# An attention layer and a quantised feed-forward layer on 8 cores: weight pieces summed earlier, the attention output transposed by DMA, the first groups reordered

## The chip, the cores and the metric

One Trainium2 chip, 8 cores. Every core runs the same program on its own half of one of four sequences and nothing passes between cores. A core has a matrix engine (TensorE, PE in the rows), a vector engine (VectorE, DVE), an activation engine (ScalarE, ACT), a general one (GpSimd, POOL) and a sequencer for transfers (SyncE, SP). All of them issue DMAs, which run on the core's 16 DMA engines. The metric is the device time in microseconds of the slowest core.

## The reference, cut to what matters

```python
xn = _layernorm(x)                                   # x: 4 x 4096 x 1024
q = xn @ Wq.T + bq;  k = xn @ Wk.T + bk;  v = xn @ Wv.T + bv
q = q * t + rotate_every_two(q) * t                  # k likewise
attn = softmax(q @ k.T / sqrt(512)) @ v              # 4096 keys, 1024 features
h  = layernorm(xn, gamma, beta)
xq = clip(round(h * 127 / rowmax|h|), -128, 127)
wq = clip(round(w / mean|w|), -1, 1)                 # one mean for each of w1, w2
h  = gelu(xq @ wq(w1).T * scales + b1)               # 4096 hidden
out = quant(h) @ wq(w2).T * scales + b2
return x + attn + out
```

The mean of |w| over all of w1 and w2 has to be known before the first weight can be quantised, so both weights (2 x 16 MB) are read twice.

## The kernel before

A core has 2048 query rows (16 tiles of 128) and 4096 key rows (8 groups of 512 rows, so 32 tiles).

**First stage.** Each of the 32 row tiles is loaded to one of eight buffers `x`, gets its mean and variance on VectorE (`row_stats`), is normalised to bf16 on ScalarE (`apply`; two of the first four tiles on VectorE) and is transposed into `xnT`: 20 tiles on TensorE (`xn_transposes`, evicted by ScalarE in `xnT_evict`), 12 by DMA from SyncE (`transpose_x`). A *unit* is 8 matmuls of 128x128 by 128x512 (`product`): one eighth of the keys or queries of one group. There are 96 units, keys of 8 groups and queries of 4 (the own half); VectorE evicts each, times its rotary table `tab` (`key_evict`). Tables of numbers (`STATS`, `NORM_AT`, `APPLY_AT`, `TRANS_AT`) say after which unit each step stands in its engine's program. Every engine runs its program strictly in order, and waits on semaphores.

**Attention tiles.** For query tile i = 0 to 15, `front(i, c)` makes eight chunks of 512 scores (8 matmuls each) in four PSUM banks; VectorE evicts each with its maximum (`score_evict`), then makes the row maximum (`row_max`); ScalarE makes the eight exponentials (`exp`, L1020), SyncE transposes each chunk by DMA (`transpose`, L383, `pt<-pr`), and `second(i, c)` multiplies the chunk with the normalised rows. ScalarE evicts the result to `ob` (`out_evict`, L1033), TensorE transposes it (`out_transposes`, L608), VectorE copies it to `obT` (L923), and `out_product` (L619, 16 matmuls) multiplies it with Wv. TensorE's order in tile i: `front(i+1, 0..3)`, with the output's transposes of tile i-1 after chunk 1; then `second(i, 0)`, `out_product(i-1)`, and from there `front(i+1, c+4)` and `second(i, c+1)` in turn; at last `second(i, 4..7)`.

Between these, 64 pieces (128x1024 fp32, 512 KB each) of w1 and w2 are loaded by GpSimd through a ring of four buffers `wst` and summed by absolute value, in tiles 0 to 5, 13 to a full tile: even pieces on ScalarE (L1052), odd ones on VectorE (L869). Then the 64 pieces are loaded again, quantised by three VectorE instructions (L874, L879, L884) and spilled as fp8 (L465), in tiles 6 to 13, about one after each chunk; L884 waits until the spill before last has left its buffer.

**Feed-forward tiles.** Tiles 16 to 31 use the same frame with quantised weights in place of keys and rows: `front` is w1 (`hidden_evict`, `gelu`), `second` is w2, and both halves of the output stand in the two banks `OB`. w1 is loaded back while the last scores are made (L472), as the keys' memory comes free.

Of the kernel before, what the change touches and what calls it, by code (L numbers as in the profile page):

```python
# [10 lines left out]
F32 = mybir.dt.float32  # L11
# [49 lines left out]
BASE = tuple(sum(16 if g < 4 else 8 for g in POS[:p]) for p in range(9))  # L61
UNITS = [(p, s) for p in range(8) for s in range(BASE[p + 1] - BASE[p])]


STATS = {13: (4,), 14: (5,), 15: (6, 7), 16: (8,), 17: (9,), 18: (10,), 19: (11,), 24: (12,), 25: (13,), 26: (14,), 27: (15,),
# [5 lines left out]
NORM_AT = {20: 4, 28: 5, 39: 6, 49: 7, 63: 8, 73: 9}  # L71
APPLY_AT = {22: (8,), 23: (9,), 24: (10,), 25: (11,), 30: (12,), 31: (13,), 32: (14,), 33: (15,),
# [4 lines left out]
TRANS_AT = {15: (4, 5, 6, 7), 26: (8,), 28: (9,), 34: (12,), 37: (13,), 48: (16,), 51: (17,), 58: (20,), 61: (21,),  # L77
# [4 lines left out]
ABS_STEP = (1, 1, 2, 2, 2, 2, 2, 1)  # L82
QUANT_STEP = {6: (0, 0, 1, 1, 1, 1, 1, 1), 7: (1, 1, 1, 1, 1, 2, 1, 1), 8: (1, 1, 1, 1, 1, 2, 1, 1)}
# [6 lines left out]
def applied(n):  # L90
    return n + 1 if n < 2 else n - 1


def build_nc():
# [29 lines left out]
    with contextlib.ExitStack() as es:  # L124
# [24 lines left out]
        with contextlib.ExitStack() as es_a:  # L149
# [3 lines left out]
            sb(es_a, "wk_pad", [128, 2048], BF16)  # L153
# [38 lines left out]
        FB, OB, VB = pb[0:4], pb[4:6], pb[6:8]  # L192

# [22 lines left out]
        a_tab = [sem(f"a_table_loaded{i}") for i in range(4)]  # L216
        a_warm = sem("a_sqrt_input_set")
# [5 lines left out]
        a_xnv = sem("a_xn_made_dve")  # L223
        a_trx = sem("a_xn_transposed")
        a_xt = [sem(f"a_xn_transposed_by_dma{i}") for i in range(2)]
# [44 lines left out]
        p_otr = sem("p_attention_out_transposed")  # L270
        p_ot = sem("p_attention_outT_evicted")
# [15 lines left out]
        def abs_chunks(i, c):  # L287
            if not 1 <= i <= 5:
                return []
            k0 = 13 * (i - 1) + sum(ABS_STEP[:c])  # L290
            return [k for k in range(k0, k0 + ABS_STEP[c]) if k < 64]

        def quant_step(i):
            return QUANT_STEP.get(i, (1,) * 8) if 6 <= i <= 13 else (0,) * 8

        def quant_chunks(i, c):
            k0 = sum(sum(quant_step(j)) for j in range(6, i)) + sum(quant_step(i)[:c])
            return range(k0, k0 + quant_step(i)[c])

        with nc.Block("layer") as blk:  # L300
            @blk.sync
            def _(e):
                def load_x(n):
                    t = tile_at(n)
                    if 10 <= n < 12:
                        e.wait_ge(a_xnv, n - 9)
                    elif 8 <= n:
                        e.wait_ge(a_xn, applied(n - 8))
                    e.dma_start(out=x[n % 8][:], in_=d["x_keys"][t * 128:(t + 1) * 128, :]).then_inc(a_x[n % 8], 16)

                def load_tab(p, b):
                    if p:
                        e.wait_ge(a_ev, BASE[p] - 8 + 2 * b + 2)
# [8 lines left out]
                def transpose_x(n):  # L322
                    p, t = n // 4, tile_at(n)
                    e.wait_ge(a_xn, applied(n))
                    e.wait_ge(a_mm, BASE[p - 1])
# [11 lines left out]
                for pi in range(8):  # L337
                    load_wq(pi)
                for n in range(4, 12):
                    load_x(n)  # L340
                for b in range(4):
                    load_tab(1, b)
                for n in range(12, 20):
                    load_x(n)
                transpose_x(10)
                transpose_x(11)
                for b in range(4):
                    load_tab(2, b)
                for n in range(20, 24):
                    load_x(n)  # L350
                transpose_x(14)
                transpose_x(15)
                for b in range(4):
                    load_tab(3, b)
                for n in range(24, 28):
                    load_x(n)
# [10 lines left out]

# [809 lines left out]
```

## Time and profile before

| what | us |
|---|---|
| median of 3 runs (lowest, highest) | 1330.76 (1242.11, 1340.33) |
| the profiled execution | 1234.93 |
| its span, core 6 | 1233.2 |
| PE busy in the span | 1149.2 |
| DVE, ACT, POOL busy | 689.4, 416.3, 307.4 |
| chain that ended last | PE 68%, DMA 14%, DVE 6%, issue 5% |

The span is the time from the first to the last instruction of the slowest core. A matmul of 512 columns shows as 380 ns because its end is modelled; what counts is the distance between starts, which the chain of waits gives. A line of the timeline has in brackets how long the engine was idle and what ended that. The granted clock (PEclk) is the mean share of full speed that TensorE was granted in a stretch.

### The profile page before, as it was taken

What the parts mean: (1) busy time and instruction counts of PE and PEld (TensorE: products, weight loads), DVE (VectorE), ACT (ScalarE), POOL (GpSimd) and SP (SyncE); (2) the same over time, 40 slices, a digit from 0 to 9 for tenths busy, and PEclk for the clock granted to TensorE, in tenths of its full rate; (3) what the DMA queues carried; (4) which work ended last, traced back from release to release, by engine and by line L of the source; (5) the groups of instructions that cost most, each with busy time, mean ns of one, the idle gap of its engine ahead of it and who ended that gap; (6) DMA issues with size and microseconds to landing.
All of it is one profiled execution on the core that took longest, in us unless ns stands there. A gap on an engine that the chain in (4) does not pass through costs nothing.

```text
span 1233.2 us, 18293 instructions; the slowest of 8 cores (1207.8 to 1233.2 us)
## 1 busy us (share of the span) xinstructions
PE 1149.2 (93%) x5410; PEld 523.8 (42%) x5410; DVE 689.4 (56%) x1386; ACT 416.3 (34%) x705; POOL 307.4 (25%) x373
## 2 busy tenths in 40 slices
PE   4799999899989989979999988799999999999998
PEld 2344444344434434434444433344444444444443
DVE  3567664244434457667777633356655565666662
ACT  2224230234444222222222222344444445544441
POOL 3300001312212112222323241133322332233310
PEclk9989999999999999989999998999999999999999
DMA  9949624969999978999899696934444454455543
GB/s 291 324 124 258 190 83 115 236 140 259 253 233 258 244 162 218 201 193 228 224 214 211 173 222 133 229 96 124 116 116 133 112 150 128 120 123 118 116 118 96
DMA packets 222865, 218.33 MB, mean 177 GB/s; under 512 B 176544, under 2 KB 176544, under 8 KB 222768
## 3 DMA queue, kind: packets, MB, share of 16 engines
q1 hardware_dynamic: 188016, 94.42, 35.9%
q0 software_dynamic: 34464, 121.69, 35.6%
q10 hardware_dynamic: 288, 1.05, 0.3%
q8 instruction: 45, 0.74, 0.3%
q14 instruction: 52, 0.43, 0.1%
HBM read 146.84 MB, written 29.36 MB: 143 GB/s over the span
## 4 chain that ended last, share of the span: by engine, by line
PE 68%; DMA 14%; DVE 6%; issue 5%; ACT 3%; SPq 2%; DVEq 0%; POOL 0%; ACTq 0%; POOLq 0%
PE pb L580 26%; PE pb L573 25%; PE pb L531 13%; DMA stg<-w_c 6%; PE pb L619 2%; DMA w1q_sp<-stg 2%; SPq L383 2%; ACT pr L1020 2%; DMA tin<-stg 1%; DMA w2q_sp<-stg 1%; DVE fb L792 1%; DVE stg L879 1%; DVE stg L874 1%; DMA pt<-pr 1%; DMA stg<-x_keys 1%
## 5 line engine op out<-in xcount | busy, mean ns | idle before, releaser
L580 PE MATMUL pb<-big,pt 128*128 128x512 bf16 (+1 forms) x2048 | 472.3, 382 | 16.7 <-DMA pt<-pr 14.9
L573 PE MATMUL pb<-big,tin 128*128 128x512 bf16 (+1 forms) x2048 | 478.7, 384 | 1.6 <-DMA tin<-stg 1.6
L580 PEld LDWEIGHTS pb<-big,pt 128*128 128x128 bf16 x2048 | 200.8, 98 | 263.2 <-issue 25.1
L573 PEld LDWEIGHTS pb<-big,tin 128*128 128x128 bf16 x2048 | 202.4, 99 | 247.0 <-issue 15.2
L1020 ACT ACTIVATE pr<-fb,st 128x512 bf16<-128x512 f32 x128 | 90.5, 708 | 258.3 <-DVE st L800 248.6
L814 DVE SCALAR_TENSOR_TENSOR fb<-pb,st,big 128x512 f32<-128x512 f32 x128 | 95.7, 749 | 122.6 <-PE pb L573 119.7
L792 DVE TENSOR_SCALAR_CACHE_REDUCE fb<-pb 128x512 f32<-128x512 f32 x128 | 87.7, 686 | 109.8 <-PE pb L573 98.7
L439 POOL DMA_DIRECT2D stg<-w_c x128 | 68.5, 536 | 308.1 <-DVE stg L879 135.5
L1044 ACT ACTIVATE fb<-fb 128x512 f32<-128x512 f32 x128 | 80.2, 628 | 175.6 <-DVE fb L814 174.1
L531 PE MATMUL pb<-xnT,wk 128*128 128x512 bf16 x512 | 115.9, 387 | 2.5 <-ACT xnT L984 2.5
L1039 ACT ACTIVATE pr<-fb,st 128x512 f16<-128x512 f32 x128 | 92.0, 800 | 28.3 <-DVE st L836 28.3
L823 DVE TENSOR_REDUCE mx<-fb 128x1 f32<-128x512 f32 x128 | 86.8, 678 | 18.9 <-ACT fb L1044 17.4
L477 POOL TENSOR_TENSOR stg<-stg 128x1024 f32<-128x1024 f32 x16 | 37.6, 2351 | 174.3 <-ACT stg L1058 172.4
L531 PEld LDWEIGHTS pb<-xnT,wk 128*128 128x128 bf16 x512 | 50.5, 99 | 64.3 <-issue 7.9
L682 DVE SCALAR_TENSOR_TENSOR big<-pb,bk,tab 128x512 bf16<-128x512 f32 x64 | 47.7, 745 | 53.2 <-PE pb L531 53.2
L1052 ACT ACTIVATE stg<-stg 128x1024 bf16<-128x1024 f32 x32 | 33.8, 1055 | 100.9 <-DMA stg<-w_c 100.6
L619 PE MATMUL pb<-wv,obT 128*128 128x512 bf16 x256 | 59.5, 387 | 8.4 <-DVE obT L923 8.4
L842 DVE TENSOR_SCALAR pr<-pr 128x512 bf16<-128x512 f16 x128 | 37.4, 304 | 47.8 <-ACT pr L1039 47.7
L884 DVE TENSOR_SCALAR stg<-stg 128x1024 fp8e4<-128x1024 bf16 x64 | 44.4, 694 | 34.5 <-DMA w1q_sp<-stg 15.8
L869 DVE TENSOR_REDUCE wsum<-stg 128x1 f32<-128x1024 f32 x32 | 38.9, 1217 | 43.3 <-DMA stg<-w_c 43.3
L531 PE MATMUL pb<-xnT,big 128*128 128x512 bf16 x256 | 56.9, 379 | 0.0
L879 DVE TENSOR_SCALAR stg<-stg 128x1024 bf16<-128x1024 f32 x64 | 44.4, 694 | 12.2 <-DVE stg L874 12.1
(84 smaller groups left out, 702.1 us busy)
## 6 DMA issues: line engine op xcount, KB each, us to landing
stg<-w_c POOLq DMA_DIRECT2D x128, 512.0 KB, 6.5
x<-x_keys SPq DMA_DIRECT2D x30, 512.0 KB, 6.2
tab<-rope_c SPq DMA_DIRECT2D x32, 256.0 KB, 4.1
partial<-xr SPq DMA_DIRECT2D x16, 512.0 KB, 5.8
stg<-x_keys POOLq DMA_DIRECT2D x16, 512.0 KB, 5.9
xr<-partial POOLq DMA_DIRECT2D x16, 512.0 KB, 4.0
big<-x_keys POOLq DMA_DIRECT2D x16, 512.0 KB, 5.1
out<-xr SPq DMA_DIRECT2D x15, 512.0 KB, 2.8
```

The source lines that it names most:

```text
L439: e.dma_start(out=wst[u % 4], in_=src).then_inc(p_ws[u % 4], 16)
L531: mm = e.matmul(PB[u % 6][:], w[:, pi * 1024 + dj * 128:pi * 1024 + (dj + 1) * 128], xnT[p % 2][:, dj * 512:(dj + 1) * 512], start=(dj == ...
L573: mm = e.matmul(FB[k % 4][:], tin[t % 2][:, j * 128:(j + 1) * 128], (big0[:, c * 4096 + j * 512:c * 4096 + (j + 1) * 512] if t < 16 else w ...
L580: return e.matmul(OB[h][:], pt[:, c * 512 + s * 128:c * 512 + (s + 1) * 128], (big1[:, c * 4096 + s * 1024 + h * 512:c * 4096 + s * 1024 + ...
L619: mm = e.matmul(VB[h][:], obT[:, j * 128:(j + 1) * 128], wv[:, j * 1024 + h * 512:j * 1024 + (h + 1) * 512], start=(j == 0), stop=(j == 7))
L792: e.tensor_scalar(out=fb[:, c * 512:(c + 1) * 512], in0=FB[k % 4][:], scalar1=1.0, scalar2=-3.0e38, op0=ALU.mult, op1=ALU.max, accum_out=m ...
L814: e.scalar_tensor_tensor(out=fb[:, c * 512:(c + 1) * 512], in0=FB[k % 4][:], scalar=stc(RQ + t - 16), in1=b1s[c], op0=ALU.mult, op1=ALU.ad ...
L823: e.reduce_max(mx8[:, c:c + 1], fb[:, c * 512:(c + 1) * 512], axis=AX.X, apply_absolute_value=True).then_inc(p_hm, 1)
L879: e.tensor_scalar(out=wob, in0=wst[u % 4], scalar1=-MAGIC32, scalar2=-1.0, op0=ALU.add, op1=ALU.max).then_inc(p_q2, 1)
L1020: e.activation(out=pr[:, c * 512:(c + 1) * 512], in_=fb[:, c * 512:(c + 1) * 512], func=AF.Exp, scale=SCORE_SCALE, bias=stc(EB + t % 2), a ...
L1039: e.activation(out=prh[:, c * 512:(c + 1) * 512], in_=fb[:, c * 512:(c + 1) * 512], func=AF.Identity, scale=stc(SX2 + t % 2), bias=stc(MAG ...
L1044: e.activation(out=fb[:, c * 512:(c + 1) * 512], in_=fb[:, c * 512:(c + 1) * 512], func=AF.Gelu).then_inc(p_ge, 1)
```

## The change

In the first stage the units have another order: the first three key units are computed in two halves of 256 columns, the first as soon as two row tiles are transposed; then come queries and keys of groups 0 and 1 in fours, and row tiles 4 to 7 are loaded ahead of the last six pieces of Wq. The second group's rotary tables are loaded by GpSimd. 24 of the 64 weight pieces are loaded by ScalarE's queue and summed by ScalarE in the first stage, ten through a pad buffer and 14 through it and `x0` to `x3`. ScalarE runs one exponential before the attention tiles. In the tiles the 40 other pieces are summed (4 in tile 0, 9 in each of tiles 1 to 4; ScalarE's share after all exponentials), and eight pieces a tile are quantised in tiles 5 to 12, two at chunk 4, one each at 5 and 6, four after chunk 7. `out_transposes` and VectorE's copy go; SyncE transposes `ob` to `obT` by two DMAs behind the tile's eight. `out_product` stands after `second(i, 1)`. In feed-forward tiles 17, 19, ... 31 the output stands in the banks `VB`.

```diff
+UNITS = (key_units(0) + query_units(0, 0, 4) + key_units(1, 0, 4) + query_units(0, 4, 8) + key_units(1, 4, 8) + query_units(1)
+         + key_units(2) + key_units(3) + query_units(3) + key_units(4) + key_units(5) + query_units(5)
+         + key_units(6) + key_units(7))
...
+EARLY = 24
+EARLY_LOAD = [28 + 4 * m for m in range(10)] + [69 + (3 * m) // 2 for m in range(14)]
+EARLY_SUM = [31 + 4 * m for m in range(10)] + [74 + (3 * m) // 2 for m in range(14)]
+ABS_TILE = (4, 9, 9, 9, 9)
+ABS_SLOT = {4: 1, 5: 1, 6: 1, 7: 2}
+QUANT_TILES = range(5, 13)
+QUANT_SLOT = {4: 2, 5: 1, 6: 1, 7: 4}
...
                     for c in range(8):
                         transpose(i, c)
+                    if 1 <= i <= 16:
+                        t = i - 1
+                        e.wait_ge(p_oa, 2 * t + 2)
+                        if t:
+                            e.wait_ge(p_wvm, 2 * t)
+                        for h in range(2):
+                            e.dma_start_transpose(
+                                out=obT[:, h * 512:(h + 1) * 512].rearrange("p (s q) -> p s q", s=4),
+                                in_=ob[:, h * 512:(h + 1) * 512]).then_inc(p_obt, 16)
...
+                for i in QUANT_TILES:
+                    k0 = 8 * (i - 5)
+                    for k in range(k0, k0 + 4):
+                        load_piece(quant_load(k))
+                    for k in range(k0, k0 + 8):
+                        if k + 4 < k0 + 8:
+                            load_piece(quant_load(k + 4))
+                        spill_piece(k)
...
-                for n in range(4):
-                    xn_transposes(n)
-                for u in range(96):
-                    product(u)
+                xn_transposes(0)
+                xn_transposes(1)
+                e.wait_ge(a_xnT, 2)
+                product(0, slice(0, 256))
+                product(1, slice(0, 256))
+                xn_transposes(2)
+                xn_transposes(3)
+                product(2, slice(0, 256))
+                e.wait_ge(a_xnT, 4)
+                for u in range(3):
+                    product(u, slice(256, 512)).then_inc(a_mm, 1)
...
-                def out_transposes(t):
...
                 def out_product(t):
-                    e.wait_ge(p_ot, t + 1)
+                    e.wait_ge(p_obt, 32 * (t + 1))
...
                     for c in range(8):
                         second(i, c)
-                        if c == 0 and 1 <= i <= 16:
+                        if c == 1 and 1 <= i <= 16:
                             out_product(i - 1)
...
-                e.wait_ge(p_od, 30)
+                e.wait_ge(p_od, 28)
```

TensorE's program in one attention tile, from `front(i+1, 0)` (L573 and L665 are `front`, L580 and L672 `second`, L619 and L705 `out_product`). Before:

```order
L573 MATMUL pb<-big,tin 128x512 x16
L608 MATMUL pb<-identb,ob 128x128 x8
L573 MATMUL pb<-big,tin 128x512 x16
L580 MATMUL pb<-big,pt 128x512 x8
L619 MATMUL pb<-wv,obT 128x512 x16
L573 MATMUL pb<-big,tin 128x512 x8
```

Now:

```order
L665 MATMUL pb<-big,tin 128x512 x32
L672 MATMUL pb<-big,pt 128x512 x8
L665 MATMUL pb<-big,tin 128x512 x8
L672 MATMUL pb<-big,pt 128x512 x8
L705 MATMUL pb<-wv,obT 128x512 x16
L665 MATMUL pb<-big,tin 128x512 x8
```

The eight transposes are gone, and the product with Wv stands 16 matmuls later, so 88 full matmuls lie between the last chunk of a tile's scores and it.

SyncE's program in the same tile. Before:

```order
L374 DMA tin<-q_sp 128x1024
L383 DMA_TRANSPOSE pt<-pr 128x4x128 x8
L409 DMA partial<-xr 128x1024
L374 DMA tin<-q_sp 128x1024
L383 DMA_TRANSPOSE pt<-pr 128x4x128 x8
```

Now:

```order
L409 DMA tin<-q_sp 128x1024
L418 DMA_TRANSPOSE pt<-pr 128x4x128 x8
L435 DMA_TRANSPOSE obT<-ob 128x4x128 x2
L453 DMA partial<-xr 128x1024
L409 DMA tin<-q_sp 128x1024
```

The two new transposes stand behind all eight of the tile, and ahead of the store of the partial output.

TensorE's program in the first groups (L531 and L614 are units, L545 and L628 the transposes of row tiles; `wk` in a row stands for the keys' weights, `big` in a unit's row for the queries'). Before, from the first unit on:

```order
L531 MATMUL pb<-xnT,wk 128x512 x64
L531 MATMUL pb<-xnT,big 128x512 x64
L545 MATMUL pb<-identb,big 128x128 x32
L531 MATMUL pb<-xnT,wk 128x512 x64
L531 MATMUL pb<-xnT,big 128x512 x24
```

Now, from the fourth unit on:

```order
L614 MATMUL pb<-xnT,wk 128x512 x40
L614 MATMUL pb<-xnT,big 128x512 x16
L628 MATMUL pb<-identb,big 128x128 x16
L614 MATMUL pb<-xnT,big 128x512 x16
L628 MATMUL pb<-identb,big 128x128 x16
L614 MATMUL pb<-xnT,wk 128x512 x32
L614 MATMUL pb<-xnT,big 128x512 x32
L614 MATMUL pb<-xnT,wk 128x512 x32
L614 MATMUL pb<-xnT,big 128x512 x40
```

The transposes of row tiles 4 to 7 moved from behind unit 15 to behind units 9 and 11; keys of group 1 now end at unit 23, and group 2 starts at unit 32 as before.

## Rows read from the trace of the kernel before

**Rows 1.** Page, part 1: busy us, share of the span, instructions.

```profile
PE 1149.2 (93%) x5410; PEld 523.8 (42%) x5410; DVE 689.4 (56%) x1386; ACT 416.3 (34%) x705; POOL 307.4 (25%) x373
```

**Rows 2.** Windows, core 6: us, busy of each engine, PEclk, DMA share, GB/s.

```profile
25.00:50.00 25.00, 25.00 (x118) 11.29 (x117) 11.80 (x17) 0.00 (x0) 12.66 (x14) 1.00 1.01 340
...
255.50:700.00 444.50, 417.39 (x1971) 190.48 (x1970) 265.55 (x520) 124.66 (x296) 107.16 (x187) 0.98 0.94 219
700.00:827.40 127.40, 109.38 (x487) 47.72 (x486) 46.86 (x105) 42.40 (x74) 35.50 (x43) 0.91 0.76 171
827.40:1214.00 386.60, 386.60 (x1793) 175.15 (x1790) 238.96 (x490) 183.25 (x254) 117.94 (x81) 1.00 0.49 123
```

**Rows 3.** Waits of PE: us in total, times, longest.

```profile
PE pb L608 <- ACT ob L1033: 25.9, 9, 7.9
PE pb L580 <- DMA pt<-pr: 14.9, 6, 4.3
PE pb L580 <- DVE xr L847: 1.8, 1, 1.8
```

**Rows 4.** Timeline of PE, first stage: start, us, instruction, in brackets idle and releaser.

```profile
22.01 15.38 PE L531 MATMUL pb<-xnT,wk 128*128 128x512 bf16 x64 [1.25 <-ACT xnT L984]
64.85 16.13 PE L531 MATMUL pb<-xnT,wk 128*128 128x512 bf16 x64 [1.25 <-ACT xnT L984]
95.53 5.34 PE L531 MATMUL pb<-xnT,wk 128*128 128x512 bf16 x24
```

**Rows 5.** Timeline of ACT: the rows of group 2; the start of the tiles.

```profile
79.25 4.64 ACT L975 ACTIVATE big<-x,st 128x1024 bf16<-128x1024 f32 x4 [0.54 <-DVE st L708]
225.91 1.28 ACT L1020 ACT_TABLE_LOAD   x1 [31.41 <-DVE st L800]
```

**Rows 6.** Tile xnT on SP, 87.3 to 91: the last two transposes of group 2.

```profile
L327 SPq DMA_TRANSPOSE xnT<-big x2: 1260/1429/1598, 87.4 to 89.0; - x2
DMA to landing us min/median/max: 5.5/5.6/5.8
```

**Rows 7.** Timeline of PE, attention tiles.

```profile
297.56 0.69 PE L608 MATMUL pb<-identb,ob 128*128 128x128 bf16 x8 [2.65 <-ACT ob L1033]
298.05 5.25 PE L573 MATMUL pb<-big,tin 128*128 128x512 bf16 x16
...
699.32 7.07 PE L580 MATMUL pb<-big,pt 128*128 128x512 bf16 x32
709.68 0.61 PE L608 MATMUL pb<-identb,ob 128*128 128x128 bf16 x8
710.13 3.62 PE L573 MATMUL pb<-big,tin 128*128 128x512 bf16 x16
...
803.22 5.24 PE L619 MATMUL pb<-wv,obT 128*128 128x512 bf16 x16 [8.45 <-DVE obT L923]
```

**Rows 8.** Timeline of SP: start, us, instruction, for tiles 12, 14 and 16.

```profile
636.41 11.56 SPq L383 DMA_TRANSPOSE pt<-pr  x8
...
702.05 26.64 SPq L383 DMA_TRANSPOSE pt<-pr  x8
...
783.03 17.99 SPq L383 DMA_TRANSPOSE pt<-pr  x8
```

**Rows 9.** Tile pt on SP: last transposes of tiles 11 and 12 (612:617, 644:650).

```profile
DMA to landing us min/median/max: 6.0/6.3/7.1
...
DMA to landing us min/median/max: 5.5/7.2/8.4
```

**Rows 10.** The same for tile 6 (440:445), a tile with few loads.

```profile
DMA to landing us min/median/max: 2.4/2.8/3.1
```

**Rows 11.** The same for tile 8 (508:512).

```profile
DMA to landing us min/median/max: 11.2/12.1/12.6
```

**Rows 12.** DMA view, 825 to 840: eight transposes alone; queue q1's share.

```profile
q1 hardware_dynamic: 4352, 1.05, 36.0%
...
pt<-pr SPq DMA_TRANSPOSE x8, 2.4
```

More of the change, by code:

```diff
@@ L90, in applied @@
 def applied(n):
-    return n + 1 if n < 2 else n - 1
+    return n + 1 if n < 3 else n
 def build_nc():
@@ L216, in build_nc @@
         a_tab = [sem(f"a_table_loaded{i}") for i in range(4)]
+        a_tab1 = [sem(f"a_second_table_loaded{i}") for i in range(4)]
         a_warm = sem("a_sqrt_input_set")
@@ new lines, in _ @@
+                for pi in range(4):
+                    cast_wq(pi)
+                second_tab(0)
+                second_tab(1)
+                for pi in range(4, 8):
+                    cast_wq(pi)
+                for b in range(2):
+                    second_tab(2 + b)
+                    spill_q(0, b)
+                for b in range(2, 4):
+                    spill_q(0, b)
+                for o in range(1, 4):
+                    for b in range(4):
+                        spill_q(o, b)
@@ L443, in _ @@
                 e.wait_ge(a_mm, 96)
-                for u in range(4):
-                    stage(u)
                 e.dma_start(out=bb[:], in_=d["bv_bc"]).then_inc(p_bb, 16)
@@ L517, in _, with product @@
             def _(e):
-                def product(u):
-                    p, s = UNITS[u]
-                    pi, own = s % 8, s >= 8
+                def product(u, part=slice(0, 512)):
+                    p, own, pi = UNITS[u]
                     if u >= 6:
@@ L990, in _, with early_slot, early_turn, early_load @@
                 e.activation(out=stc(WARM + 1), in_=stc(WARM), func=AF.Sqrt)
+                def early_slot(k):
+                    return 4 if k < 10 else (k - 10) % 5
+                def early_turn(k):
+                    return sum(early_slot(j) == early_slot(k) for j in range(k + 1))
+                def early_load(k):
+                    if early_turn(k) > 1:
+                        e.wait_ge(p_abA, max(j for j in range(k) if early_slot(j) == early_slot(k)) + 1)
+                    elif k >= 10:
+                        e.wait_ge(a_xn, applied(27))
+                    e.dma_start(out=early[early_slot(k)][:], in_=wsrc(k)).then_inc(a_es[early_slot(k)], 16)
+                def early_sum(k):
+                    piece = early[early_slot(k)]
+                    e.wait_ge(a_es[early_slot(k)], 16 * early_turn(k))
+                    e.activation(out=piece[:], in_=piece[:], func=AF.Abs, accum_out=wsum[:, k:k + 1]).then_inc(p_abA, 1)
                 norm_sqrt(0)
```

313 lines of the change are left out of this document (171 added, 142 removed).

## The prediction

> **What bounds the kernel now.** First the page's busy shares [rows 1]: TensorE is busy 93% of the span, no other engine over 56%. Then the windows [rows 2], to see which part of that is bare work: from 827.4 to 1214 TensorE is never idle at a granted clock of 1.00, and 14 tiles of 128 matmuls take 386.6 us, so a full matmul costs 386.6 / 1792 = 0.2157 us. That half is at its floor. From 255.5 to 700 (attention tiles 1 to 13) it is idle 444.5 - 417.4 = 27.1 us, loses 2% of 444.5 = 8.9 us to the clock, and spends 13 x 0.45 us = 5.9 on the output's transposes (709.68 to 710.13, [rows 7]): 41.9 us over the bare products, 3.2 a tile. From 700 to 827.4 (tiles 14 to 16) the same sum is 18.0 + 11.5 + 1.4 = 30.9 us. The waits [rows 3] name the causes: 25.9 us for `ob`, since the exponentials ahead of it on ScalarE come late when VectorE or ScalarE stand waiting for weight pieces; 14.9 us for chunks transposed by DMA. In the first stage TensorE waits between groups 0 and 1: the units of group 0 could end at 22.01 + 128 x 0.2157 = 49.6, and group 1 starts at 64.85, 15.2 us later [rows 4].
>
> **How an attention tile runs in the new order.** Call F the end of a tile's last chunk of scores. In tile 14, F = 699.32 [rows 7] and SyncE starts the chunk transposes at 702.05 [rows 8], F + 2.7; this one had no late exponential. Eight take 11.56 us in tile 12 [rows 8], 1.4 each. The two of `ob` are next on SyncE: the second begins at F + 2.7 + 11.6 + 1.4 = F + 15.7. It lands L later. TensorE reaches `out_product` after 88 matmuls, F + 19.0, and everything behind it on TensorE waits: the rest of the next scores, and so the next row maximum. The wait is therefore L - 3.3 us, and comes again in every tile. `ob` itself is ready earlier (before, TensorE read it at F + 10.4 in tile 14 with no wait, [rows 7]), so SyncE's queue, not ScalarE, decides.
>
> L by rows: 2.8 us where few loads run [rows 10], 6.3 and 7.2 in the quantising tiles 11 and 12 [rows 9], 12.1 in tile 8 [rows 11]. In the new quantising tiles VectorE handles four pieces right after the row maximum, and GpSimd issues the next tile's four loads (2 MB) behind the last spill, which by an estimate from the order is F + 11 to F + 15, just when the two transposes go out. I take 6.3, the nearest row: a wait of 3.0. After a wait of 2.65 us 16 matmuls took 5.25 us instead of 3.62 [rows 7], the granted clock having fallen to its lower level: 1.6 more. So 4.6 us in each of tiles 5 to 12, 36.8.
>
> **The sum, against the profiled execution of 1234.93 us.**
>
> 1. Start and group 1. Halved units can start when two of four tiles are transposed: between 0 and 5.2 us (three units); I take 3.6, since the weights' casts also have to arrive. The chain from statistics to `xnT` starts after unit 7 instead of 13, with four units over it instead of two, and hands rows 4 and 5 on before 6 and 7: it saves between 3.5 and 15.2 of the 15.2 us; I take 5, because VectorE, ScalarE and the loads of x are the same. Together -8.6.
> 2. Group 2. From the first `apply` at 79.25 [rows 5] to the last transpose's landing, 89.0 + 5.6 = 94.6 [rows 6], is 15.3 us, and group 2 begins at 95.53 [rows 4], 0.9 to spare. The batch's factors now come after unit 25 instead of 21, group 2 still at unit 32: 4 x 8 x 0.2157 = 6.9 us less room. A new wait of 6.0, and 1.6 of clock: +7.6 (0 if the transposes land in 2.8 and find an empty queue).
> 3. The 24 early sums cost nothing where they are: ScalarE is busy 34% of the span [rows 1] and TensorE does not read them. Their loads share the DMA engines with the row transposes; group 3's have more room than group 2's. If that cover fails, it is item 2 again for one group, 8 us.
> 4. ScalarE's exponential ahead of the tiles takes the table load of 1.28 us [rows 5] out of the first wait for `pt` (4.3 us, [rows 3]): -1.3.
> 5. Tiles 1 to 13. Gone: the 41.9 us, all of it; nine pieces a tile instead of 13, then quantising behind the row maximum, let the exponentials start at F + 1.8. New: tiles 5 to 12, 36.8; tiles 1 to 4 with fewer loads lie between 0 (L = 2.8) and 4.6, and I take 2 each, nearer to the quiet row, with ScalarE's last piece perhaps a little late: 8; tile 13, with no weight traffic, arrives at F + 18.5 and waits 0. Together 44.8: +2.9. VectorE's copy of `obT` (0.7 us a tile) is gone but lay beside other work. GpSimd issues the same eight loads and spills in a quantising tile, only later in it.
> 6. Tiles 14 to 16. In tile 14 the transposes took 26.64 us [rows 8], beside w1's return. With the product waiting for the two behind them, that is between 0 and about 24 us of new wait. Only the first five w1 chunks are asked for by then: 3.75 MB at 340 GB/s [rows 2] is 11.0 us, ten transposes at 0.68 (36.0% of 15 us by eight, [rows 12]) 6.8, so they arrive at F + 2.7 + 17.8 + 2.8 = F + 23.3: 4.3, with the clock 5.9. The rows, gamma and beta (2 MB) have been loaded a tile earlier. Tile 15 like a quantising tile, 4.6. Tile 16: the product with Wv waited for VectorE's copy until 803.22 [rows 7]; now it waits for SyncE, whose eight end at 783.03 + 17.99 [rows 8], so 801.0 + 1.4 + 2.8 = 805.2, but 16 matmuls (3.5) are done before: 1.5 better than the 10.4 (8.45 and clock). 5.9 + 4.6 + 9 = 19.5 against 30.9: -11.4.
> 7. The end. The last tile no longer waits for its bank: -1.8 [rows 3]. The other feed-forward tiles are at their floor: 0.
>
> Sum: -8.6 + 7.6 - 1.3 + 2.9 - 11.4 - 1.8 = -12.6, so **1222 us**, 1.0% under the profiled execution.
>
> **Rivals.**
>
> *The transposes arrive in time.* While the tile's eight are in flight (F + 3 to F + 14) the new order issues hardly any weight load, and the old tiles, from which my L comes, issued one after each chunk. If L stays at or under 3.3, item 5's 44.8 us go: 1178. If they halve, 1200. For it: tile 6 [rows 10]. Against it: the four loads that go out together at the wrong moment, and a DMA share that was 0.94 over these tiles [rows 2]. The Trainium skill (Advanced Engine Details and Errata, X-Bar Transpose (TRN2)) holds that transposing DMAs are as fast as regular ones; by that a transpose of 128 KB would occupy the engines about 0.4 us (an estimate), and this rival would be the likeliest. The trace does not agree: 0.68 us each, alone [rows 12].
>
> *The transposes arrive very late, and the kernel gets slower.* Place: `out_product` in tiles 5 to 12. If the four spills and four loads queue as in tile 8 (L = 12.1, [rows 11]), the wait is 8.8 + 1.6 = 10.4, 5.8 more in eight tiles: 1222 + 46 = 1269. It decides from L = 11 on (37 us over eight tiles). For it: two more transposes a tile on engines at 0.94. Against it: eight loads a tile where tile 8 of the old order may have had more in flight at once, and no late VectorE. The Trainium skill (VectorE: DVE Perf Modes, The three transpose paths) gives 390 ns for a 128x128 block on TensorE and 1309 ns by DMA, and its rules send such blocks to TensorE; taken one after another on the path, 16 tiles of eight would cost 118 us more, an estimate of about 1340. The rows disagree on both sides: a block cost TensorE 0.45 / 8 us [rows 7], and two DMAs of four blocks issue in 2.8.
>
> *Group 2 does not wait,* because the row transposes find a shorter queue: item 2 goes, 1215.
>
> *The change does not do what it says*: VectorE, four pieces in a row with two spill buffers, holds the next tile's evictions back past F + 15.5, and the old lateness stays beside the new wait. It gives the second rival's price, and I count it there.
>
> **How the numbers follow.** Forecast 0.46; first rival 0.34 (half of it in full); second 0.15; third 0.05. A measurement here can tell about 2% from no change. Faster by over 2% (below 1210) is the first rival, 0.34; within 2% the forecast and the third, 0.51; slower 0.15. The forecast's own range is 1205 to 1245; with the rivals it is 1180 to 1262, like for like with the profiled execution. The median of the runs shown is 1330.76, 1.078 times that execution, though the kernel is the same in all; 1222 x 1.078 = 1317. Since a timing may come out at either level, the upper end is 1320.
>
> **What would show each step.** A wait PE <- DMA `obT<-ob` of about 3 us in each of tiles 5 to 12, near 0 in tile 13, 4 in tile 14, and no wait for `ob`; landings of 6 us there (under 3.3: first rival; over 11: second). A PE wait of 6 us for `xnT` at unit 32, and group 1 starting 9 us earlier relative to the units done. The exponentials at F + 1.8 in all quantising tiles. The last gap gone. If SyncE needs much less than 11 us for eight transposes, or the clock stays up after waits of 3 us, the tile sum is wrong in my disfavour.

## The result: 7.6% slower, by two new waits

| what | before | changed |
|---|---|---|
| median of 4 runs each, us | 1286.43 | 1331.36 |
| the profiled execution | 1234.93 | 1325.40 |
| span of its slowest core | 1233.2 | 1323.8 |
| first stage ends (first score matmul) | 210.50 | 242.46 |
| from there to the end | 1022.7 | 1081.3 |

The ratio is 1.0759, 95% interval 1.0592 to 1.0925. Forecast were 1222 us and a range of 1180 to 1320; like for like with the profiled execution the range ended at 1262, and 1325 lies 63 us above it. In some executions the cores of one die are granted a lower clock and the time is up to 135 us longer, and these are left out of every ratio here, though not of the medians, so that a ratio says more than two medians. The kernel before has one run more here than ahead of the prediction, which moves its median. The profiled cores are two different ones, core 6 before and core 2 now.

The page of the changed kernel, parts 1 and 4, answers to [rows 1]. TensorE's share fell from 93% to 87%, and DMA landings (18%) and SyncE's queue (SPq 14%) stand on the chain that ended last:

```profile
PE 1158.1 (87%) x5306; PEld 521.6 (39%) x5306; DVE 670.8 (51%) x1357; ACT 429.7 (32%) x731; POOL 292.1 (22%) x353
...
PE 58%; DMA 18%; SPq 14%; issue 4%; ACT 2%; DVE 2%; POOL 1%; ACTq 0%; DVEq 0%; POOLq 0%
```

Waits of PE (us in total, times, longest), against [rows 3]:

```profile
PE pb L705 <- DMA obT<-ob: 97.7, 16, 16.8
PE pb L614 <- DMA xnT<-big: 26.0, 2, 14.5
PE pb L628 <- ACT big L1053: 19.0, 3, 14.1
PE pb L672 <- DMA pt<-pr: 9.7, 5, 3.7
PE pb L614 <- ACT xnT L1062: 8.7, 3, 6.1
```

The 25.9 us of waits for `ob` are gone, as is the last gap of 1.8. In their place TensorE waits 97.7 us for the attention output's transposes, in all 16 tiles, and in the first stage 34.7 us for `xnT` where the units waited 2.5 before. The 19.0 us for the first normalised rows (`big`) are not new: the kernel before has 19.6 there.

**In the tiles.** Timeline of PE, the product with Wv of tiles 10, 13 and 14, each row with the wait ahead of it:

```profile
649.10 6.21 PE L705 MATMUL pb<-wv,obT 128*128 128x512 bf16 x16 [6.54 <-DMA obT<-ob]
...
770.43 5.29 PE L705 MATMUL pb<-wv,obT 128*128 128x512 bf16 x16 [8.85 <-DMA obT<-ob]
...
820.14 6.03 PE L705 MATMUL pb<-wv,obT 128*128 128x512 bf16 x16 [16.79 <-DMA obT<-ob]
```

Sixteen matmuls took 5.2 to 6.3 us after a wait of 2.6 us or more instead of 3.6, part of that time at the lower level of the clock: over 383.85 to 389.15, behind a wait of 2.63 us, the granted clock was 0.68. The view of the tile `obT` on SyncE over 470 to 720 gives the landing of the 14 transposes of tiles 6 to 12; that of tile 11 and what GpSimd issues beside it follow (timelines of SP and POOL):

```profile
DMA to landing us min/median/max: 4.5/9.7/12.9
```

```profile
677.84 3.58 SPq L435 DMA_TRANSPOSE obT<-ob  x2
```

```profile
676.24 0.54 POOL L524 DMA_DIRECT2D w2q_sp<-stg  x1 [2.45 <-DVE stg L969]
676.77 2.11 POOL L520 DMA_DIRECT2D stg<-w_c  x4
```

SyncE issues the two transposes 1.1 us after GpSimd has begun to issue the next tile's four loads (2 MB). Tile 11's land after a median of 9.7 us and TensorE waits 5.79 us.

**In the first stage.** Timelines of PE at group 2, SP just before, and ACT at group 5:

```profile
84.61 3.62 PE L614 MATMUL pb<-xnT,big 128*128 128x512 bf16 x16
102.70 7.64 PE L614 MATMUL pb<-xnT,wk 128*128 128x512 bf16 x22 [14.47 <-DMA xnT<-big]
```

```profile
85.72 10.65 SPq L368 DMA_TRANSPOSE xnT<-big  x4
```

```profile
166.67 1.06 ACT L1085 ACTIVATE pad<-pad 128x1024 f32<-128x1024 f32 x1 [10.88 <-DMA pad<-w_c]
...
168.33 1.01 ACT L1062 COPY xnT<-pb 128x1024 bf16<-128x1024 bf16 x1 [0.51 <-ACT pad L1085]
```

Group 2 waits 14.5 us for its row transposes, and group 7 another 11.6 us for its own (at 226.26). In between ScalarE stands 10.9 us in front of an early piece that has not landed, and the eviction of `xnT` for group 5 stands behind it in ScalarE's program: TensorE waits 6.1 us.

### The profile page after: what moved, and what is told of

It is laid out like the page before. It is cut to its first block, busy times and chain, and to the rows that moved or that the text cites. A ratio compares the mean times of both kernels' runs of the same rounds, so it can differ in the third digit from the quotient of the medians.

```text
span 1323.8 us, 18093 instructions; the slowest of 8 cores (1287.0 to 1323.8 us)
## 1 busy us (share of the span) xinstructions
PE 1158.1 (87%) x5306; PEld 521.6 (39%) x5306; DVE 670.8 (51%) x1357; ACT 429.7 (32%) x731; POOL 292.1 (22%) x353
## 4 chain that ended last, share of the span: by engine, by line
PE 58%; DMA 18%; SPq 14%; issue 4%; ACT 2%; DVE 2%; POOL 1%; ACTq 0%; DVEq 0%; POOLq 0%
PE pb L672 23%; PE pb L665 20%; SPq L418 10%; DMA obT<-ob 10%; PE pb L614 8%; PE pb L705 6%; DMA stg<-w_c 3%; SPq L435 2%; DMA pad<-w_c 2%; DMA xnT<-big 2%; SPq L368 2%; DMA stg<-wv_c 1%; DMA big<-wk_c 1%; DVE bst L774 1%; ACT pr L1133 1%
## 5 line engine op out<-in xcount | busy, mean ns | idle before, releaser
L672 PE MATMUL pb<-big,pt 128*128 128x512 bf16 (+1 forms) x2048 | 467.0, 379 | 10.4 <-DMA pt<-pr 9.7
L665 PE MATMUL pb<-big,tin 128*128 128x512 bf16 (+1 forms) x2048 | 466.8, 379 | 0.0
L672 PEld LDWEIGHTS pb<-big,pt 128*128 128x128 bf16 x2048 | 199.9, 98 | 253.7 <-issue 13.8
L665 PEld LDWEIGHTS pb<-big,tin 128*128 128x128 bf16 x2048 | 200.5, 98 | 241.3
L705 PE MATMUL pb<-wv,obT 128*128 128x512 bf16 x256 | 84.6, 503 | 97.7 <-DMA obT<-ob 97.7
L614 PE MATMUL pb<-xnT,wk 128*128 128x512 bf16 (+1 forms) x536 | 121.8, 389 | 35.2 <-DMA xnT<-big 26.0
L520 POOL DMA_DIRECT2D stg<-w_c x104 | 55.7, 538 | 303.9 <-DVE stg L964 154.6
L614 PEld LDWEIGHTS pb<-xnT,wk 128*128 128x128 bf16 x536 | 54.2, 102 | 98.7 <-issue 46.3
L705 PEld LDWEIGHTS pb<-wv,obT 128*128 128x128 bf16 x256 | 30.1, 122 | 152.1 <-issue 141.2
L995 DVE TENSOR_TENSOR xr<-pb,bb 128x512 f32<-128x512 f32 x32 | 22.1, 691 | 109.5 <-PE pb L705 109.5
L561 POOL TENSOR_TENSOR stg<-stg 128x1024 f32<-128x1024 f32 x16 | 37.6, 2352 | 158.2 <-ACT stg L1170 158.2
L614 PE MATMUL pb<-xnT,big 128*128 128x512 bf16 x256 | 57.9, 382 | 0.0
L1164 ACT ACTIVATE stg<-stg 128x1024 bf16<-128x1024 f32 x20 | 21.1, 1055 | 110.8 <-DMA stg<-w_c 110.4
L959 DVE TENSOR_SCALAR stg<-stg,st 128x1024 f32<-128x1024 f32 x64 | 48.2, 753 | 11.2 <-DMA stg<-w_c 11.2
```

What stands on the lines that cost most here:

```text
L520: e.dma_start(out=wst[m % 4], in_=src).then_inc(p_ws[m % 4], 16)
L614: mm = e.matmul(PB[u % 6][:, part], w[:, pi * 1024 + dj * 128:pi * 1024 + (dj + 1) * 128], xnT_v(p)[:, dj, part], start=(dj == 0), stop=(d ...
L665: mm = e.matmul(FB[k % 4][:], tin[t % 2][:, j * 128:(j + 1) * 128], (big0[:, c * 4096 + j * 512:c * 4096 + (j + 1) * 512] if t < 16 else w ...
L672: return e.matmul((VB if t >= 17 and t % 2 else OB)[h][:], pt[:, c * 512 + s * 128:c * 512 + (s + 1) * 128], (big1[:, c * 4096 + s * 1024 ...
L705: mm = e.matmul(VB[h][:], obT[:, j * 128:(j + 1) * 128], wv[:, j * 1024 + h * 512:j * 1024 + (h + 1) * 512], start=(j == 0), stop=(j == 7))
```

## The experiments

Two theories lay ready. One: the product with Wv waits for the transposes of `ob`, because of their place behind eight others on SyncE or because of the loads that they land among. Two: the early pieces, free in the forecast, hold up the first stage. Against them stood the new quantising order, DMA engines that are simply full, and the reordered groups themselves. "Rest" below is the span less the end of the first stage, on the profiled core.

### 1. The transposes back on TensorE

```diff
+                        if c == 1 and 1 <= i <= 16:
+                            out_transposes(i - 1)
-                        for h in range(2):
-                            e.dma_start_transpose(
-                                out=obT[:, h * 512:(h + 1) * 512].rearrange("p (s q) -> p s q", s=4),
-                                in_=ob[:, h * 512:(h + 1) * 512]).then_inc(p_obt, 16)
```

> Edit: in the changed kernel the attention output is transposed by TensorE again (eight transposes after the next tile's second chunk of scores, VectorE copies them), the product with Wv stays where the change put it; all else as changed. Theory A (the added time in the tiles is out_product waiting for the two transposes by DMA): the 97.7 us of waits for obT go, with them most of the 2% of clock, 16 x 0.45 = 7 us of transposes come back, and as their place (F + 9) is near the moment ob is ready, up to 2 us a tile of waits for ob return: 1325 - 97.7 - 20 + 7 + 20 = about 1235, range 1220 to 1255; the tiles come back to about 617 us and the first stage stays at 242. Rival B (the new order of quantising costs the tiles by itself, by late row maxima or evictions): waits appear elsewhere and the time stays over 1290. Rival C (the DMA engines are simply full in the tiles, and the eight chunk transposes become late as well): waits for pt grow where obT's go, 1270 to 1300.

Measured: 1220.3 us, 0.993 of before (0.989 to 0.997). The first stage ends at 243.5, as late as in the changed kernel; the rest is 979.0 us against 1081.3, and 43.7 below the kernel before. Windows over 480 to 700, which lie almost wholly in the quantising tiles: 8 to 13 of before, 6 to 11 of the changed kernel, 7 to 13 of this one (columns as in [rows 2]):

```profile
480.00:700.00 220.00, 206.31 (x975) 93.96 (x974) 159.70 (x313) 41.38 (x108) 63.55 (x107) 0.98 0.91 211
```

```profile
480.00:700.00 220.00, 183.19 (x791) 79.62 (x790) 130.77 (x252) 34.50 (x90) 48.87 (x88) 0.91 0.73 188
```

```profile
480.00:700.00 220.00, 218.19 (x1053) 100.33 (x1052) 161.40 (x318) 48.29 (x126) 58.34 (x106) 1.00 0.82 219
```

Theory A holds, and rivals B and C fall: with its transposes on TensorE the new quantising order runs at 218.2 of 220 us busy, better than before. The engines were not full either, as the DMA share was 0.73 in the kernel with the long landings and 0.91 before. The DMA form at the change's place costs about 102 us (1081.3 - 979.0), 6.4 a tile.

### 2. The early pieces cut to eight columns

```diff
-                    e.dma_start(out=early[early_slot(k)][:], in_=wsrc(k))
+                    e.dma_start(out=early[early_slot(k)][:, 0:8], in_=wsrc(k)[:, 0:8])
```

The sums shrink with the loads: ScalarE's 1.06 us for each piece go as well.

> Edit: in the changed kernel the 24 early weight pieces keep their loads, sums and semaphores in place, but each handles 8 of 1024 columns (the rest of these pieces' sums is left out). Theory A (the early loads of 512 KB each slow the row transposes of the first stage, and a late load blocks ScalarE in front of the evictions): the first stage ends near 242.5 - 11.6 - 6.1 - 6 with their clock, about 215, the time is 1325 - 27 = about 1298, and the wait for xnT before group 2 falls from 14.5 to about 6 us. Rival B (the reordered groups cost it by themselves, the early loads nothing): the first stage still ends near 240 and the time stays within 8 us of 1325. In either case the waits for obT in the tiles stay near 98 us.

Measured: 1311.6 us, 1.060 of before (1.047 to 1.073), which by the ratio is about 1302. Six cores end the first stage at 210.5 to 213.7 us; cores 2 and 3, whose granted clock was 0.82 from 100 to 205 us, end it at 234.2 and 236.1. The changed kernel's cores have 225.4 to 244.8, those of before 209.9 to 215.1. Waits of PE on core 4:

```profile
PE pb L705 <- DMA obT<-ob: 87.9, 16, 11.6
...
PE pb L614 <- DMA xnT<-big: 8.2, 1, 8.2
```

Theory A: the whole loss of the first stage is the early pieces'. On this core the row transposes on SyncE landed after a median of 4.3 us instead of 8.5, and ScalarE stood 7.7 us for pieces in the pad instead of 30.3 (on the changed kernel's profiled core it was 10.4 and 37.6). Reordering the groups alone costs and brings nothing: a group 1 that starts earlier, and 8 us of wait at group 2.

### 3. The DMA form alone, in the kernel before

The hunk of the change on SyncE in the old kernel, without TensorE's transposes and VectorE's copy, the product after `second(i, 1)`.

> Edit: in the kernel before, only the attention output goes by DMA (two transposes behind the tile's eight on SyncE, product with Wv one chunk of scores later), nothing else of the change. Theory A (the wait comes from SyncE's queue and a landing of 6 to 13 us under the weight traffic, whatever the order of quantising): out_product waits 2 to 9 us in each tile, 60 to 100 us in all, while the 25.9 us of waits for ob and the 7 us of transposes go: 1235 + 35 to + 75, so 1270 to 1310. Rival B (the burst of four loads behind the last spill in the new quantising order makes the landing long; with loads spread over the chunks it is short): waits of 0 to 3 us, 1215 to 1240. The first stage stays at 210.5 in both.

Measured: 1319.9 us, 1.065 (1.057 to 1.074), waits of 110.4 us in 15 tiles. The landings are 17.7 us in tile 1, between 4.0 and 15.0 a tile in tiles 2 to 14 (a median of 12.8 in tiles 2 to 5, 7.5 in tiles 6 to 12) and 2.5 in tiles 15 and 16. Rival B falls: this kernel issues its loads spread over the tile, and its transposes are late all the same. In tile 8 the scores end at 545.3, and the eight start at 550.64, 5.4 us later instead of 2.7; the two of `ob` land in 8.2 (timelines of SP and PE):

```profile
561.38 3.00 SPq L399 DMA_TRANSPOSE obT<-ob  x2
```

```profile
571.84 6.13 PE L619 MATMUL pb<-wv,obT 128*128 128x512 bf16 x16 [7.41 <-DMA obT<-ob]
```

By the geometry of the prediction the wait is L - 3.3 plus the late start: 8.2 - 3.3 + 2.7 = 7.6 us; it was 7.41. One part of the change makes the old kernel nearly as slow as the whole change does.

### 4. The transposes two chunks earlier on SyncE

```diff
                     for c in range(8):
                         transpose(i, c)
+                        if c == 5 and 1 <= i <= 16:
+                            t = i - 1
+                            e.wait_ge(p_oa, 2 * t + 2)
...
```

> Edit: in the changed kernel the two transposes of the attention output are issued after the sixth of a tile's eight chunk transposes on SyncE, not behind all eight. Theory A (place on the queue and the burst of loads decide): they start 3 to 4 us earlier, at F + 10 to F + 11, and ahead of the four loads; the waits for obT fall from 98 to 20 to 50 us, the two last chunks come some 3 us later and cost little; 1325 - 60 = about 1265, range 1245 to 1290. Rival B (the engines are full throughout, landing stays 10 us): each wait shrinks by 3 to 4 us only where the whole queue is moved, but the last chunks' waits for pt grow as much: 1310 to 1330.

Measured: 1241.9 us, 1.009 (1.005 to 1.013), better than either had it. The waits for `obT` are 18.1 us, of which 13.9 lie in the two tiles at 729 and 802. Over 450 to 690 (16 transposes) the landing is

```profile
DMA to landing us min/median/max: 2.6/3.6/8.2
```

instead of 9.7. GpSimd's program is unchanged, and the burst of four still comes; the transposes are now just ahead of it (timelines of SP and POOL in one tile):

```profile
620.39 2.48 SPq L435 DMA_TRANSPOSE obT<-ob  x2
```

```profile
622.51 2.11 POOL L520 DMA_DIRECT2D stg<-w_c  x4
```

Both parts of Theory A act: the transposes start two chunks, 2.8 us, earlier, and they land 6 us sooner. What place and landing do apart is the sixth experiment's question.

### 5. Both undone

The edits of the first and the second experiment together.

> Edit: in the changed kernel the attention output is transposed by TensorE again, as in the first experiment, and the 24 early pieces are cut to 8 of 1024 columns, as in the second (their sums are left out for the most part). If the two costs are all that the change adds and they lie in different stages, they add: 1220 from the first experiment less about 26 us (first stage ending near 213 instead of 240) = 1195, range 1188 to 1203, that is 2 to 4% under the kernel before. Rival: the time won in the first stage is lost again in the first tiles (the loads for them come at the same time as before), and it stays near 1215.

Measured: 1204.7 us, 0.972 (0.963 to 0.982), which by the ratio is about 1195, as expected. All eight cores end the first stage at 209.2 to 216.5; the profiled core ends it at 216.3 and has a rest of 973.8. The two costs lie apart and add. What is left of the change, without most of the early sums' work, is worth 2.8%.

### 6. The loads to be quantised cut to eight columns

```diff
-                    e.dma_start(out=wst[m % 4], in_=src).then_inc(p_ws[m % 4], 16)
+                    n = 8 if m >= 48 else 1024
+                    e.dma_start(out=wst[m % 4][:, 0:n], in_=src[:, 0:n]).then_inc(p_ws[m % 4], 16)
```

> Edit: in the changed kernel the 64 loads of weight pieces to be quantised bring 8 of 1024 columns each (the quantised weights are therefore not the real ones); instructions, spills and semaphores stay. Theory A (in tiles 5 to 12 the landing of the two transposes is long because the four loads of the next tile go out with them): landings of obT there fall from 7 to 13 us to about 3, the 52 us of waits in those eight tiles fall under 10, and the time falls by 40 to 60 us, to 1265 to 1285. Rival B (the place behind the eight chunk transposes decides, the queue is late whatever the loads do): SyncE reaches the two transposes no earlier, waits of 3 us or more a tile remain, 1290 to 1315. The first stage and tiles 1 to 4 keep their waits in both.

Measured: 1250.0 us, 1.020 (1.012 to 1.029). The product does not wait once between 454 and 698 us; the 12 transposes from 470 to 640 land in

```profile
DMA to landing us min/median/max: 2.5/3.2/5.2
```

They still stand behind the eight, which take 10.5 to 11.6 us. So the place on the queue is harmless by itself in these tiles, and the loads' traffic makes the wait. Where other loads run, TensorE still waits: 6.1 us at 704.82, as two rows, gamma and beta are loaded, and 14.1 at 752.58, beside w1's return. The gain of 75 us is more than was expected: 50 of waits (97.7 to 47.4), 15 of slow matmuls behind them, and 10 whose place is open.

### 7. Sixteen early pieces, placed apart

```diff
-EARLY = 24
-EARLY_LOAD = [28 + 4 * m for m in range(10)] + ...
-EARLY_SUM = [31 + 4 * m for m in range(10)] + ...
-ABS_TILE = (4, 9, 9, 9, 9)
+EARLY = 16
+EARLY_LOAD = [13, 20, 41, 48, 55, 62, 69, 70, 71, 72, 84, 85, 86, 87, 88, 90]
+EARLY_SUM = [19, 30, 47, 54, 61, 73, 79, 80, 81, 82, 89, 92, 93, 94, 95, 95]
+ABS_TILE = (8, 10, 10, 10, 10)
```

> Edit: as the first experiment (attention output transposed by TensorE), with 16 early pieces instead of 24, whose loads stand away from the row transposes of groups 2, 3 and 7 and five to ten units ahead of their sums instead of three to five; tile 0 then sums 8 pieces and tiles 1 to 4 ten each. Theory A (the early loads cost time where they meet row transposes and where ScalarE waits for a piece): the first stage ends near 216 to 222 instead of 240, the tiles lose at most 5 us by their eight more pieces: 1220 - 20 + 3 = about 1203, range 1195 to 1214. Rival B (any early load costs by its bytes alone, or the eight more pieces in the tiles bring the late exponentials back): 1215 to 1230.

Measured: 1209.5 us, 0.985 (0.973 to 0.998). All eight first stages end between 210.8 and 214.9, as without early traffic, though 8 MB of it are left. On the profiled core ScalarE stood 9.4 us for pieces in the pad, 8.6 of it at 60.34 where no wait of TensorE came of it, and 6.0 us for those in `x0` to `x3` (37.6 and 20.1 in the changed kernel). The row transposes landed after a median of 7.5 us, nearer to the 10.4 than to the 4.3, and the stage did not pay for it. Rival B falls: not the bytes cost, but where they meet the row transposes and how soon the sum asks for them. This kernel changes the number of pieces and their places together; which of the two does more wasn't separated.

### 8. The product one chunk later

```diff
-                        if c == 1 and 1 <= i <= 16:
+                        if c == 2 and 1 <= i <= 16:
                             out_product(i - 1)
```

This stands on top of the fourth experiment, and VectorE's addition moves with the product.

> Edit: as the fourth experiment (the two transposes of the attention output behind the sixth chunk's), and the product with Wv stands behind the third chunk of the second product instead of the second, 16 matmuls = 3.5 us later; VectorE's addition one chunk later too. Theory A (what is left of the waits for obT, 18 us, is a matter of room): they fall under 5 us, 1242 - 15 = about 1227, range 1218 to 1235. Rival B (the later addition delays the store of the partial output on SyncE and with it the next tile's transposes): waits for pt rise instead, 1240 to 1260.

Measured: 1231.9 us, 1.000 (0.995 to 1.005), within the range. But the mechanism expected is not what the profiled core shows: its waits for `obT` stand at 24.8 us in 5 tiles, the longest 12.6, not under 5. Where the 10 us against the fourth experiment come from stays open.

### 9. Group 2's rows four units earlier

```diff
-NORM_AT = {24: 4, ...
-APPLY_AT = {26: (8,), 27: (9,), 28: (10,), 29: (11,), ...
+NORM_AT = {20: 4, ...
+APPLY_AT = {22: (8,), 23: (9,), 24: (10,), 25: (11,), ...
```

The statistics move from units 20 to 23 to units 16 to 19, TensorE's two transposes to units 24 and 26.

> Edit: as the seventh experiment (16 early pieces placed apart, attention output transposed by TensorE), and the statistics, factors and applications of row tiles 8 to 11 stand four units earlier, which is where they stood before the change relative to group 2. Theory (the wait of 8 to 10 us ahead of group 2, left even without early pieces, is the price of the reordering's later batch): it goes, with about 1 us of clock: 1209 - 9 = about 1200, range 1194 to 1206; the first stage ends near 203. Rival (the chain to group 2 is bound by the loads of its rows or by the queries' spills, not by its place): the wait stays and the time is within 3 us of the seventh's, 1206 to 1212.

Measured: **1195.6 us, 0.974 (0.969 to 0.980)**: it beats both kernels. The wait ahead of group 2 went from 10.3 to 3.9 us and the first stages end at 203.8 to 210.7. The chain that ended last is TensorE at 83% (before 68, changed 58), and over 480 to 700 TensorE never stands, at a granted clock of 1.00:

```profile
PE 83%; DMA 8%; issue 3%; ACT 2%; DVE 1%; POOL 1%; SPq 0%; ACTq 0%; DVEq 0%; POOLq 0%
```

```profile
480.00:700.00 220.00, 220.00 (x1063) 101.28 (x1062) 152.42 (x305) 49.42 (x127) 61.24 (x106) 1.00 0.81 213
```

### 10. The DMA form behind chunk 5, with that first stage

The edit of the fourth experiment with the tables of the seventh and the ninth.

> Edit: as the ninth experiment, but the attention output goes by DMA behind the sixth chunk's transpose, as in the fourth, so that both kinds of transpose are compared with an undisturbed first stage. Theory A (at that place the DMA form still waits some 18 us in all, for ob on SyncE and for the landing in tiles 13 to 16, against 7 us of transposes and 7 us of waits for ob on TensorE): 5 to 15 us slower than the ninth, 1205 to 1215. Rival B (the waits of the fourth experiment came from the late first stage; without it the DMA form gains its 7 us): 1190 to 1198.

Measured: 1224.8 us, 0.998 (0.995 to 1.002), 29 slower than the ninth and beyond Theory A's 5 to 15. The waits for `obT` are 42.3 us. The worst tile (timelines of SP, POOL and PE):

```profile
611.25 3.62 SPq L436 DMA_TRANSPOSE obT<-ob  x2
```

```profile
612.29 2.11 POOL L521 DMA_DIRECT2D stg<-w_c  x4
```

```profile
629.07 1.44 PE L705 MATMUL pb<-wv,obT 128*128 128x512 bf16 x3 [11.05 <-DMA obT<-ob]
```

The first of the two landed in 4.4 us, the second, issued at 612.5 when the burst had begun, in 16.3. In the fourth experiment's tile above both were out before it began (620.39 and 622.51). A microsecond or two of order between two queues decides, and nothing in the program fixes that order. On TensorE the same work is 0.45 us a tile [rows 7].

### 11. No early piece

`EARLY = 0`, `ABS_TILE = (12, 13, 13, 13, 13)`, with the added pieces at chunks 5 and 6; otherwise as the seventh.

> Edit: as the seventh experiment but with no early piece at all: the attention tiles sum 12 and then 13 pieces each, as before the change, still behind all exponentials on ScalarE. Theory A (early sums relieve tiles 1 to 4, whose 13 pieces made exponentials and row maxima late): 5 to 12 us slower than the seventh, 1214 to 1222, with new waits for ob or pt in tiles 1 to 5. Rival B (the tiles were late because of where the pieces stood, not how many they were): within 4 us of the seventh, 1205 to 1213. The first stage ends near 213 in both.

Measured: 1249.1 us, 1.017 (1.009 to 1.024), 40 slower than the seventh, and far beyond Theory A's 5 to 12. The direction holds and Rival B falls. Waits of PE, and ACT's timeline in one tile:

```profile
PE pb L694 <- ACT ob L1153: 53.5, 7, 12.4
```

```profile
359.83 1.06 ACT L1171 ACTIVATE stg<-stg 128x1024 bf16<-128x1024 f32 x1 [4.22 <-DMA stg<-w_c]
360.79 0.19 ACT L1171 ACTIVATION_READ_ACCUMULATOR stg<-stg 128x1 f32 x1
360.88 0.71 ACT L1140 ACTIVATE pr<-fb,st 128x512 bf16<-128x512 f32 x1
```

ScalarE stands for a tile's last pieces to land, the next tile's exponentials are behind them, and `ob` behind those. TensorE waits 9.2 to 12.4 us for `ob` in each of tiles 1 to 5. Early sums are worth having; the change placed them badly.

## Why the prediction was wrong, by its steps

**Items 1 and 2, start, group 1, group 2: right.** Group 1's keys started at 52.6, and group 2's rows could have started at 88.0 instead of 95.5: -7.5, forecast -8.6. The wait at group 2 was forecast as 6.0. It is 8.2 without the early traffic (second experiment, core 4) and 14.5 with it. The net of both items, forecast -1.0, is what the first stage shows when item 3 is out of it: 210.5 to 213.7 us against 209.9 to 215.1.

**Item 3, the early sums at zero: wrong**, the first of two steps that failed. I counted their busy time on ScalarE and asked whether TensorE reads them. It doesn't, but ScalarE's program is in order, and a sum that waits for its piece holds up evictions that TensorE does read. Their loads also took the row transposes from 4.3 to 8.5 us of landing (core 4). How the loss divides between the two is not shown. The fallback price of 8 us was too small as well: the first stage ended 32.0 us later on the profiled core than on that of before, and core by core 11 to 34 us later.

**Item 4, the table load: right in place.** It ran at 237.43, ahead of the tiles. The first wait for `pt` fell from 4.3 to 3.7 us, less than the 1.3 forecast.

**Item 5, tiles 1 to 13.** What goes did go: the first experiment has 218.2 of 220 us busy over 480 to 700, at a clock of 1.00, and in the changed kernel the exponentials start at F + 1.8 in tiles 6 to 14. The geometry, a wait of L - 3.3, held in tiles 6 to 11 to 1.4 us: tile 10 had L = 10.1 and waited 6.54, tile 11 had 9.7 and 5.79. **L was mis-sized**, the second step that failed: 6.3 assumed, a median of 9.7 in tiles 6 to 12. In tiles 5 to 12 the waits came to 46.2 us and the slow matmuls behind them to 44.8 - 8 x 3.62 = 15.8, together 62.0 against 36.8.

Tiles 1 to 4 waited 14.3 us and lost 4.2 to the clock, against 8, and for another reason than L. In tiles 2 to 5 the two transposes landed in 2.5 to 2.8 us, the quiet value, yet TensorE waited 1.5 to 3.0. SyncE began the eight at F + 4.2 to F + 5.4, not F + 2.7, because ScalarE stood for a tile's last weight piece with the next exponentials behind it. In tile 3 (F = 362.06, the row maximum ready at 363.64; timeline of ACT):

```profile
364.48 1.06 ACT L1164 ACTIVATE stg<-stg 128x1024 bf16<-128x1024 f32 x1 [8.22 <-DMA stg<-w_c]
365.44 0.19 ACT L1164 ACTIVATION_READ_ACCUMULATOR stg<-stg 128x1 f32 x1
365.53 0.71 ACT L1133 ACTIVATE pr<-fb,st 128x512 bf16<-128x512 f32 x1
```

In tile 1, the largest with 8.71, VectorE had stood 6.29 us for a piece ahead of the row maximum, and the landing was 5.6. It is item 3's error again, a load's wait inside an ordered program; the prediction had it as "perhaps a little late" and the eleventh experiment has it at full size.

Tile 13 was to wait 0 and waited 8.85, its landing at 13.4. It is free of weight loads, but not of loads: as the two transposes go out at 755.93, GpSimd issues two rows, gamma and beta, 512 KB each (timeline of POOL):

```profile
755.39 0.54 POOL L552 DMA_DIRECT2D stg<-x_keys  x1
756.32 0.54 POOL L566 DMA_DIRECT2D stg<-gamma_bc  x1 [0.40 <-issue]
756.85 0.53 POOL L567 DMA_DIRECT2D stg<-beta_bc  x1
757.37 0.53 POOL L552 DMA_DIRECT2D stg<-x_keys  x1
```

Item 6 names these 2 MB as "loaded a tile earlier" and item 5 leaves them out of that tile. In the sixth experiment, with the weight loads cut, the same four are there at 691.96 to 694.47 and the wait is 6.1 us.

The 6.3 for L was "the nearest row". It came from chunk transposes of old tiles in which the loads were spread; I had seen the burst of four, counted it for the second rival, and did not let it move L. The rows gave 12.1 as the other end [rows 11]. Nor was 6.3 right for spread loads: the third experiment has a median of 7.5 in the same tiles. With L = 9.7 the working of item 5 would have given 6.4 + 1.6 = 8.0 a tile, 27 us more over eight tiles, and a forecast of 1249.

**Item 6, tiles 14 to 16.** Forecast 5.9, 4.6 and 9. They were 16.79 + 2.4 = 19.2, 2.3 + 0 = 2.3 and 9.28 + 2.6 = 11.9, so tile 14 alone misses by 13, from a landing of 20.0 us beside w1's return, which begins at 793.53. Its bounds of 0 to 24 us held it, the value I took did not.

**Item 7, the end: right.** -1.8.

The tiles together took 60.4 us more to the feed-forward part, where items 4 to 6 had -9.8. The rows above account for 60 of the 70 (25 in tiles 5 to 12, 10.5 in tiles 1 to 4, 10.5 in tile 13, 14 in tiles 14 to 16); the other 10, among them 9.7 us of waits for `pt`, stay open.

**The rivals.** The second rival had mechanism, place and sign: transposes that land late among the four loads. It stood at 0.15 with 1269 us, and the result lies 56 us beyond it, 32 of them in the first stage. Each case was priced with the first stage at its best, so the misses could not add up in the range. Which loads delay the landing was shown by the sixth experiment (gone with the loads) and the fourth (gone when issued just ahead of them).

The prices of the Trainium skill (VectorE: DVE Perf Modes, The three transpose paths) led to an estimate of about 1340. The direction was right, as TensorE's form is 102 us faster here, and the nearness of the figure is luck: the trace bears out another reason, since the same two DMAs land in 2.5 to 2.8 us in tiles 2 to 5 and in 9.7 among loads, and 32 us of the loss lie in the first stage.

The Trainium skill (DMA: Bandwidth & Descriptors, Issuing engines are not separate DMA queues) says that DMAs started by different engines run on the same 16 DMA engines and interleave. The trace agrees: SyncE's transposes landed in 9.7 us beside GpSimd's loads and in 3.2 with these cut.

## What to carry to other kernels

A DMA that replaces a short TensorE operation on the critical path is priced by its landing among the transfers that its moment brings, not by a median of calm stretches; list what every queue issues within a few microseconds of it. Work put on an idle engine is free only if its wait is free: look at what stands behind it in that engine's program and give its load time to land. A load that one item of the sum mentions belongs in every item whose transfers it meets. And when several steps are each costed at their best, add the ones that share a cause, here DMA landings under load, before drawing the range.

## What the runs showed of the hardware

The landing of a transposing DMA went with the order of issue against a burst more than with the mean load: with the DMA share at 0.73 over 480 to 700 the landing was 9.7 us, while the kernel before had 7.2 for its chunks at a share of 0.91, and in the tenth kernel two transposes 1.2 us apart landed in 4.4 and 16.3 us around the burst's first load. A burst is not needed for a late landing, as the third experiment's 7.5 us among spread loads show.

After a wait of 2.63 us at 383.85 the granted clock was 0.68 over the next 16 matmuls, which took 5.3 us instead of 3.6. After waits of 1.45 and 1.48 us (349.98 and 418.26) and of 2.31 us (856.10) they took 3.61. Between 2 and 3 us the length of the wait alone does not tell: in the third experiment waits of 2.12, 2.16 and 2.86 us left the 16 matmuls at 3.61.
